# A graph network's first pass written out, its sums two steps behind, with a rearranged prologue

**Trace summary.** One profiled execution on the slowest core, in us unless ns is written; L12 is line 12 of the kernel. 1 busy time (PEld: TensorE's weight loads), 2 busy tenths in 40 slices (PEclk: granted clock), 3 DMA queues, 4 the chain that ended last, 5 costly groups with the idle time before them and its releaser, 6 DMA issues.

```text
span 2743.8 us, 65825 instructions
## 1 busy us (share of the span) xinstructions
PE 2157.4 (79%) x18911; PEld 1584.1 (58%) x18912; DVE 1773.0 (65%) x6022; ACT 1312.5 (48%) x3789; POOL 1893.5 (69%) x2644
## 2 busy tenths in 40 slices
PE   1877787777877887868878877888878878788786
PEld 1766676676555655545656555555655555555455
DVE  7887877779656555555566556555555566665568
ACT  2444444444545444444455445544445454554443
POOL 3665656567776777777777777777777777777740
PEclk9999989986667566676566567665565576665667
DMA  3766656651112221221222122122122122212101
GB/s 92 237 211 193 196 188 194 191 146 30 36 36 41 44 44 36 44 44 36 44 44 43 38 44 44 36 44 44 36 44 44 36 44 44 44 37 44 36 17 25
DMA packets 175708, 196.91 MB, mean 72 GB/s; under 512 B 95203, under 2 KB 97939, under 8 KB 173265
## 3 DMA queue, kind: packets, MB, share of 16 engines
q1 hardware_dynamic: 125078, 138.90, 18.3%
q0 software_dynamic: 50048, 51.35, 10.0%
HBM read 184.87 MB, written 5.25 MB: 69 GB/s over the span
## 4 chain that ended last, share of the span: by engine, by line
POOL 37%; issue 23%; PE 16%; DVE 13%; DMA 6%; DVEq 3%; ACT 1%; ACTq 0%; SPq 0%; POOLq 0%
POOL XS L527 37%; DMA XS<-x_dram,dst_bs 6%; PE psM L1365 3%; PE psS L1406 3%; PE psV L1365 3%; DVE XS L664 2%; DVE big L673 2%; PE psT L1360 1%; PE psN L1355 1%; DVE O L815 1%; DVEq L683 1%; DVEq L701 1%; PE psX L1355 1%; PE psN L1243 1%; DVE XS L756 1%
## 5 line engine op out<-in xcount | busy, mean ns | idle before, releaser
L527 POOL DMA_INDIRECT XS<-x_dram,dst_bs x1564 | 1490.6, 953 | 486.6 <-issue 447.7
L812 DVE SCALAR_TENSOR_TENSOR l_st<-l_st,alpha,rsum 64x1 f32 x782 | 169.4, 217 | 549.9 <-PE psM L1365 272.1
L1406 PE MATMUL psS<-XT,Ubuf 96*128 96x512 f32 x522 | 432.8, 926 | 17.1 <-ACT Ubuf L1093 16.8
L884 DVE TENSOR_REDUCE rmax<-psS 128x1 f32<-128x512 f32 x391 | 270.4, 692 | 42.8 <-issue 18.6
L1365 PEld LDWEIGHTS psV<-XS,PT 128*128 128x128 f32 x1568 | 294.1, 279 | 2.1 <-ACT PT L1142 1.6
L1365 PE MATMUL psV<-XS,PT 128*128 128x64 f32 x1568 | 292.9, 353 | 0.7 <-ACT PT L1142 0.7
L1365 PEld LDWEIGHTS psM<-XS,dst_bs 128*128 128x128 f32 x1560 | 291.7, 278 | 2.0 <-ACT dst_bs L1142 1.5
L1365 PE MATMUL psM<-XS,dst_bs 128*128 128x64 f32 x1560 | 290.7, 353 | 0.7 <-ACT dst_bs L1142 0.7
L1142 ACT COPY PT<-psT 128x512 f32<-128x512 f32 x196 | 114.9, 586 | 362.4 <-PE psT L1360 361.9
L1355 PEld LDWEIGHTS psN<-ident,XS 128*128 128x128 f32 x390 | 58.4, 186 | 377.3 <-issue 376.9
L1142 ACT COPY dst_bs<-psT 128x512 f32<-128x512 f32 x195 | 114.3, 586 | 334.8 <-PE psT L1360 333.8
(11 more groups left out here) (276 smaller groups left out, 4377.2 us busy)
## 6 DMA issues: line engine op xcount, KB each, us to landing
big<-in_edge_attr_2x SPq DMA_DIRECT2D x195, 512.0 KB, 4.2
big<-dst_turned SPq DMA_DIRECT2D x49, 512.0 KB
XS<-x_dram,dst_bs POOLq DMA_INDIRECT x1564, 2.4
O<-codes_dram SPq DMA_DIRECT2D x200, 6.0 KB
x_dram<-x SPq DMA_DIRECT2D x12, 128.0 KB, 1.9
out<-big SPq DMA_DIRECT2D x12, 128.0 KB
codes_dram<-O SPq DMA_DIRECT2D x3, 384.0 KB
big<-in_src SPq DMA_DIRECT2D x1, 768.0 KB
```

The lines of the kernel that those rows point to most:

```text
L527: pool.indirect_dma_start(xs(k, j), None, x1_dram, bass.IndirectOffsetOnAxis(ap=idx2[b % SB][:, k * CPP + j:k * CPP + j + 1], axis=0)).the ...
L812: dve.scalar_tensor_tensor(out=ls, in0=ls, scalar=al[half], in1=rs[half], op0=ALU.mult, op1=ALU.add)
L884: dve.tensor_reduce(rmax[:, q:q + 1], psSc[q][:, :], AX_X, ALU.max)
L1406: pe.matmul(psSc[1 - a][:, :], Ubuf[1 - a][:, :], XT[(J - 1) % 3][:, :], start=True, stop=True).then_inc(s_done, 1)
```

**Timings so far.**

| What | us |
|---|---|
| time, median of three (lowest to highest) | 2746.96 (2744.47 to 2753.01) |
| the profiled execution: time, and its span | 2745.98, 2743.8 |
| busy: TensorE, VectorE, ScalarE, GpSimd | 2157.4, 1773.0, 1312.5, 1893.5 |
| chain that ended last: GpSimd's indirect loads (second layer) | 37% of the span |
| waits, 60 to 600 us: VectorE's product (line 688), for "issue" | 54.7 in 85 waits, longest 5.1 |
| waits, 60 to 600 us: TensorE's sums, for GpSimd's product (line 450) | 51.0 in 88 (psM), 38.3 in 84 (psN) |
| one step of GpSimd, line 450 to the end of line 471 | 2.12 |
| VectorE's compare over the lanes (line 668) | 0.35 |

**Task.**

```python
zmax = jnp.max(z, axis=-1, keepdims=True)
q = GAMMA * zmax[src] * e1 + e0                 # e0, e1: 200000 x 64
sum_q = jax.ops.segment_sum(q, dst, num_segments=n)
sum_ac = jax.ops.segment_sum(e1, dst, num_segments=n)
z_new = BETA * z + (1.0 - BETA) * sum_q / (sum_ac + 1e-06)
deg = jax.ops.segment_sum(jnp.ones(dst.shape, dtype=z.dtype), dst, num_segments=n)
x = _layernorm(x + jnp.where(deg[:, None] > 0, z_new, z))
...
s = jnp.einsum('hef,hef->eh', Q[:, receiver], K[:, sender]) * scale   # second layer: attention
```

**Modification.** All 196 steps are written out. The window registers of VectorE and GpSimd are loaded for seven steps at once. TensorE's sums run two steps behind the lanes, and VectorE's additions three; `hz` and `near` get four buffers each; the distances stand ahead of the lanes in a step. The lane selector is laid out with the lanes innermost. In the prologue ScalarE clears `acc` and `present` and casts `dst`, GpSimd makes the squares of the codes, and the two large index loads no longer wait for VectorE. Small declarations, asserts and the last additions of a pass are left out here.

```diff
-    UN = 28
+    UN = NS
+    LG = 7
     HEAD = UN
     RQ = 7
     W = 24
@@ -49,6 +50,7 @@
     LANES = NB
     S2 = 8
     SB = 3
+    HB4 = 4
...
-        hz = [XS[:, k * SJ * 2 * W:(k + 1) * SJ * 2 * W].rearrange("p (j w) -> p j w", j=SJ) for k in range(3)]
-        hzX = hz[2]
+        hz = [XS[:, k * SJ * 2 * W:(k + 1) * SJ * 2 * W].rearrange("p (j w) -> p j w", j=SJ) for k in range(HB4)]
...
-        near = [dst_bs[:, k * CH:(k + 1) * CH].bitcast(BF16) for k in range(2)]
+        near = [t.bitcast(BF16) for t in (dst_bs[:, 0:CH], dst_bs[:, CH:2 * CH], XS[:, S2 * CPP * D - CH:S2 * CPP * D], dst_bs[:, 3 * CH:4 * CH])]
...
-        part = dst_bs[:, 3 * CH:3 * CH + 7 * W].bitcast(F32)
+        part2 = Pm[:, SJ * LANES:SJ * LANES + 4 * W]
+        part1 = PT[:, SJ * LANES:SJ * LANES + 2 * W]
...
+            sp.dma_start(src_raw[0:TM, :], src[0:TM * RE].rearrange("(a b) -> a b", b=RE)).then_inc(s_sall, 16)
+            sp.dma_start(dst_raw[0:TM, :], dst[0:TM * RE].rearrange("(a b) -> a b", b=RE)).then_inc(s_dall, 16)
             sp.wait_ge(s_init, 1)
-            load_words(src_raw, src, s_sall)
-            load_words(dst_raw, dst, s_dall)
+            load_rest(src_raw, src, s_sall)
+            load_rest(dst_raw, dst, s_dall)
...
-                    sp.wait_ge(seg_done, seg0 + (t - S1 + 3))
+                    sp.wait_ge(seg_done, seg0 + (t - S1 + 4))
...
-            pool.iota(lane_ids, [[1, LANES], [0, SJ]], base=0, channel_multiplier=0,
+            pool.iota(lane_ids, [[0, SJ], [1, LANES]], base=0, channel_multiplier=0,
...
-            pool.memset(acc, 0.0).then_inc(s_acc0, 1)
             pool.memset(ones[:, :], 1.0)
-            pool.wait_ge(s_coded, 144)
-            pool.wait_ge(s_rel, 1)
-            pool.memset(present, 0.0).then_inc(s_pres0, 1)
-
-            lo_p = [pool.alloc_register(f"low{q}") for q in range(4)]
+            pool.wait_ge(s_codes, 1)
+            pool.tensor_tensor(sq_a, row_a, row_a, ALU.mult)
+            pool.wait_ge(s_codes, 2)
+            pool.tensor_tensor(row_q, row_b, row_b, ALU.mult).then_inc(s_squares, 1)
+            pool.wait_ge(s_squares, 1)
+            pool.tensor_tensor(row_q, row_q, sq_a, ALU.add).then_inc(s_codes, 1)
+            pool.wait_ge(s_pres0, 1)
+
+            lo_p = [pool.alloc_register(f"low{q}") for q in range(2 * LG)]
...
-                hot4 = hz[k % 2].rearrange("p (h j) w -> p h j w", h=2)
+                h2 = part2.rearrange("p (h j w) -> p h j w", h=2, j=2)
+                h1 = part1.rearrange("p (h w) -> p h w", h=2)
+                hot4 = hz[k % HB4].rearrange("p (h j) w -> p h j w", h=2)
                 vv = pool.snap(pcc, min_val=1)
-                if k % 2 == 0:
-                    pool.load(lo_p, visits[0:1, bass.ds(t * 2, 4)])
-                oa, ob = (present[:, bass.ds(pool.snap(r, min_val=0, max_val=AN - W), W)] for r in lo_p[k % 2 * 2:k % 2 * 2 + 2])
+                if t % LG == 0:
+                    pool.load(lo_p, visits[0:1, t * 2:t * 2 + 2 * LG])
+                oa, ob = (present[:, bass.ds(pool.snap(r, min_val=0, max_val=AN - W), W)] for r in lo_p[t % LG * 2:t % LG * 2 + 2])
                 pool.wait_ge(hot_done, vv)
                 pool.wait_ge(zm_done, vv)
-                weighed(hz[k % 2], zm[k % 4]).then_inc(hz_done, 1)
+                weighed(hz[k % HB4], zm[k % 4]).then_inc(hz_done, 1)
...
-            for s, n in ((sel_done, 2), (hz_done, 1), (half_added, 2), (add_done, 3), (seg_done, 2), (deg_read, 2), (deg_done, 1), (s_pass, 1)):
+            for s, n in ((z_done, 4), (sel_done, 2), (hz_done, 2), (half_added, 3), (add_done, 4), (seg_done, 3), (deg_read, 2), (deg_done, 1), (s_pass, 1)):
...
-            link(dve.tensor_tensor(sq_a, row_a, row_a, ALU.mult))
-            link(dve.tensor_tensor(row_q, row_b, row_b, ALU.mult))
-            link(dve.tensor_tensor(row_q, row_q, sq_a, ALU.add))
-            dve.sem_inc(s_codes, 1)
-
-            dve.wait_ge(s_dall, 48)
-            link(dve.tensor_copy(dst_all, dst_raw))
+            dve.wait_ge(s_dcast, 1)
...
-                dve.tensor_tensor(hi_hot[q].rearrange("p (w j) -> p w j", j=SJ), lane_ids.rearrange("p (w j) -> p w j", j=SJ),
-                                  hi_col[:, bass.ds(t, 1), :].broadcast_to([P, LANES, SJ]), ALU.is_equal).then_inc(hi_done, 1)
+                dve.tensor_tensor(hi_hot[q].rearrange("p (j w) -> p j w", j=SJ), lane_ids.rearrange("p (j w) -> p j w", j=SJ),
+                                  hi_col[:, bass.ds(t, 1), :].rearrange("p s j -> p (s j)").unsqueeze(2).broadcast_to([P, SJ, LANES]), ALU.is_equal).then_inc(hi_done, 1)
...
-                sums_of = not (isinstance(t, int) and t < 2)
+                sums_of = not (isinstance(t, int) and t < 3)
                 vv = dve.snap(tc, min_val=1)
-                if sums_of and k % 2 == 0:
-                    dve.load(lo_d, visits[0:1, bass.ds(t * 2 - 4, 4)])
+                if sums_of and (t - 3) % LG == 0:
+                    dve.load(lo_d, visits[0:1, t * 2 - 6:t * 2 - 6 + 2 * LG])
                 if sums_of:
-                    la, lb = lows(k)
-                dve.wait_ge(z_done, vv)
+                    la, lb = lows(t - 3)
+                dve.wait_ge(z_done, vv + 4)
                 dve.wait_ge(hi_done, vv)
-                dve.tensor_tensor(picked[k % 2].rearrange("p (j w) -> p j w", j=SJ), psZ[k % 2][:, 0:SJ * LANES].rearrange("p (j w) -> p j w", j=SJ),
-                                  hi_hot[k % 2].rearrange("p (w j) -> p j w", j=SJ), ALU.mult).then_inc(sel_done, 1)
+                dve.tensor_tensor(picked[k % 2], psZ[k % 2][:, 0:SJ * LANES], hi_hot[k % 2], ALU.mult).then_inc(sel_done, 1)
                 dve.wait_ge(seg_done, vv)
                 dve.wait_ge(deg_read, vv)
-                hots(hz[k % 2][:, :, 0:W], rel_of(t)).then_inc(hot_done, 1)
+                hots(hz[k % HB4][:, :, 0:W], rel_of(t)).then_inc(hot_done, 1)
                 dve.wait_ge(hot_done, vv)
                 dve.tensor_reduce(zm[k % 4][:, :], picked[k % 2].rearrange("p (j w) -> p j w", j=SJ), AX_X, ALU.add).then_inc(zm_done, 1)
                 if sums_of:
-                    add_sums(la, psG[k % 2], 0).then_inc(half_added, 1)
+                    add_sums(la, psG[(k + 1) % 2], 0).then_inc(half_added, 1)
                 hi_hots(t + 1, (k + 1) % 2)
                 if sums_of:
                     dve.wait_ge(half_added, vv)
-                    add_sums(lb, psG[k % 2], 1).then_inc(add_done, 1)
+                    add_sums(lb, psG[(k + 1) % 2], 1).then_inc(add_done, 1)
...
+            act.wait_ge(s_zcol, 1)
+            act.copy(big[:, ta:ta + 2 * AN], zero[:, :].broadcast_to([P, 2 * AN])).then_inc(s_acc0, 1)
+            act.wait_ge(s_dall, 48)
+            act.copy(dst_all, dst_raw).then_inc(s_dcast, 1)
...
+            act.wait_ge(s_coded, 144)
+            act.wait_ge(s_dcast, 1)
+            act.copy(present, zero[:, :].broadcast_to([P, AN])).then_inc(s_pres0, 1)
             keep_columns(rel, s_relc, s_relT)
...
-                act.wait_ge(sel_done, vv)
+                act.wait_ge(z_done, vv)
                 for h in range(2):
-                    last = act.activation(near[k % 2][:, h * CH:(h + 1) * CH], psD[k % 2][h][:, :], ACT.Relu,
+                    last = act.activation(near[k % 4][:, h * CH:(h + 1) * CH], psD[k % 2][h][:, :], ACT.Relu,
...
-                pe.wait_ge(oh_done, vv)
-                pe.wait_ge(sel_done, vv)
-                lanes(k)
-                if not (isinstance(t, int) and t < 1):
-                    sums_step(k - 1, vv)
                 if k % 2 == 0:
                     u = (k + 2) // 2
                     nxt = pe.snap(vv + 1, min_val=1)
@@ -1274,6 +1279,11 @@
                         rows_of(u // 2)
                     pe.wait_ge(oh_done, nxt)
                     distances(u // 2 % RQ, u % 2)
+                pe.wait_ge(oh_done, vv)
+                pe.wait_ge(sel_done, vv)
+                lanes(k)
+                if not (isinstance(t, int) and t < 2):
+                    sums_step(k - 2, vv)
...
-                sums_step(NS - 1, pe.snap(pc, min_val=1))
+                left = pe.snap(pc, min_val=1)
+                sums_step(NS - 2, left)
+                sums_step(NS - 1, pe.snap(left + 1, min_val=1))
```

More of the change, by code:

```diff
@@ L58, in gnn_resnorm_kernel @@
     TP_ = NC // CPP
-    assert NS % UN == 0 and UN % S1 == 0 and UN % (4 * RQ) == 0 and 0 < TAIL <= P and (E - (NS - 1) * SC) % CPP == 0 and NC % CPP == 0
+    assert NS % UN == 0 and UN % S1 == 0 and UN % HB4 == 0 and NS % 2 == 0 and HEAD > 3 and HB4 * SJ * 2 * W + CH <= S2 * CPP * D and SJ * NB + 4 * W <= CH and UN % (4 * RQ) == 0 and 0 < TAIL <= P and (E - (NS - 1) * SC) % CPP == 0 and NC % CPP == 0
     assert NS * SC == EPAD and 2 * TP_ == NS and (NCH - H2) % U2 == 0 and NBL > SB and E - FULL * CH > 0 and (E - FULL * CH) % CPP == 0 and 2 * W <= D and TP_ % 16 == 2 and NS % 4 == 0
@@ L117, in gnn_resnorm_kernel @@
         eps = sb("eps", [P, 1])
+        zero = sb("zero", [P, 1])
```

(54 more changed lines are left out.)

**Effect.** Change in run time: +0.77%.

The changed kernel takes 2768.38 us (median of ten runs, 2763.62 to 2779.6) against 2749.18 us before (ten runs, 2744.47 to 2753.01). The ratio is 1.0077, 95% interval 1.0061 to 1.0093: slower by 0.8%. The profiled execution has a span of 2770.1 us against 2743.8 us.

What follows compares the result with a forecast made beforehand. VectorE's own work was put at about 2.27 us of a 2.74 us step, with TensorE and GpSimd leaving little below 2.2 us. Sum: 2747 - 86 (pass) - 10 (prologue) = 2651 us, 8 times in 10 between 2625 and 2695.

Steps and rivals of the forecast that it cites:

- a load every seven steps leaves less than 0.1 us a step: First layer's pass, VectorE: register loads add 0.27 us a step on average; loading every seven steps leaves under 0.1 us.
- The step of 2.3 us: First layer's pass: each of 196 steps falls from 2.74 to 2.3 us, saving 0.44 us a step, 86 us.
- The turns of the loop: First layer's pass: loop turns cost 0.2 us a step, some 5 us per 28 steps; writing the pass out removes them.
- The strongest way to a slower kernel: Written-out code fetched too slowly: every step waits about 0.6 us for instructions, giving about 2770 us; slower had chance 0.03.
- Lanes innermost: VectorE's step: contiguous product loses about 0.28 us from 0.87 us; the selector's compare grows from 0.35 to 0.56 us.
- The prologue: Ahead of the pass: stretched shift (4.92 us) and multiply (5.23 us) shrink, some given back; first distances about 10 us sooner.
- The rest of the program: After the first layer's pass: the second layer stays as it is, with no gain or loss counted.

**Why the prediction was wrong.**

It said 2651 us; 2768.38 us was measured, the other side of no change.

**What decided.** The main cause of the slower kernel is the loading of the window registers for seven steps at once. Fourteen words take 1.27 us when they begin at a multiple of four words and 3.17 us when they don't, which is every second time; four words took 0.32 to 0.34 us. VectorE and GpSimd each load at steps of their own, so each group of seven steps has two stalls. TensorE's sums, two steps behind the lanes, did not cover them: TensorE waited up to 3.5 us for its sums and then ran some steps at the lower clock. With all but the first load left out the pass took 467.5 us instead of 566.5, and the kernel 2665.94 us. With loads of four words for two steps, all else of the change kept, it took 2703.68 us. In the kernel before, loads for seven steps alone raised the time from 2750.92 to 2814.69 us. The place where a load begins was told apart from the number of words: sixteen words from multiples of four took 1.05 to 1.13 us, and the kernel 2704.29 us.

**The step that failed**: "a load every seven steps leaves less than 0.1 us a step". It took the 0.55 us of idle time ahead of VectorE's product as the price of one load, whatever its length (0.55 / 7 = 0.08 us a step). Measured on VectorE's sequencer: (1.32 + 3.18) / 2 = 2.25 us per load, 0.32 us a step, and the same again on GpSimd, whose load was not in the sum at all. Taking the loads out gave back (566.5 - 467.5) / 196 = 0.51 us a step. The durations of the four-word loads stood in the trace before, on the sequencers' rows and not on the engines'.

The Trainium skill, page "Runtime: NRT & Kernel Launch", section "Instruction fetch mechanics", puts a register load at about 200 ns per register even in bulk. The slow loads here come near it (3.17 us / 14 = 0.23 us); the others do not (0.32 us / 4 = 0.08 us, 1.05 us / 16 = 0.07 us), so here the price hangs on where the load begins, which the page does not say. The same page of the Trainium skill, section "The ~15µs preamble/postamble breakdown", tells of register loads from device memory. The tile read here lies in the on-chip memory, which may be part of the difference; no run shows it.

**The step of 2.3 us** was nearly right without the loads: 467.5 / 196 = 2.39 us. The prediction put GpSimd's operations at 2.12 us a step; with the loads out one round of them takes 2.30 to 2.42 us and the next follows without a gap, so GpSimd sets the step there. With four-word loads, which the prediction meant to save, 492.1 / 196 = 2.51 us is left.

**The turns of the loop** were put at some 5 us per 28 steps. In the trace before, TensorE stands, with no releaser named in the profile, at five places that lie 76 to 80 us, 28 steps, apart, each time ahead of the lanes and again within the sums that follow (waits from 60 to 600 us: total, times, longest):

```profile
PE psV L1234 <- issue: 18.1, 5, 5.3
...
PE psN L1243 <- issue: 5.7, 5, 1.5
```

That is 23.8 us, or 4.8 us a turn, before what the lower clock behind them costs. So the price of a turn was about right, but the prediction counted 0.2 us for each of 196 steps, 39 us, where the trace has five such stalls. The written-out pass without loads shows no TensorE wait for its sums of over 0.6 us: these stalls are gone, and the written-out code is fetched in time. The strongest way to a slower kernel that the prediction named, 0.6 us a step waiting for instructions, was the wrong one; that its time, about 2770 us, lies next to the 2768.38 us measured is chance.

**Lanes innermost**: the product was to lose 0.28 us and the compare to gain 0.21; measured 0.87 to 0.57 and 0.35 to 0.56 us. Both terms held. "VectorE: DVE Perf Modes" of the Trainium skill, section "What auto-detection actually checks", asks for 16-bit tensors with a step of 1 in the faster two-input mode; the compare's new operand, repeated innermost, has not, and the trace agrees (0.35 us before, 0.56 us after).

**The prologue** was to gain 10 us and gained 5.0. The two stretched operations shrank as forecast, by 3.7 and 5.1 us, and three others, standing behind GpSimd's products, stretched by 3.2, 3.4 and 3.8 us (5.13, 4.67 and 6.04 us against 1.97, 1.23 and 2.29). The prediction said that part would be given back and put no number to it. That these three are what halved the gain is read from the trace; no run tested the prologue by itself.

**The rest of the program** was to stay and took 5.2 us more in the profiled run; it was 2142.6 to 2153.2 us in the experiments too, with no change made there. The reason is not settled, and it is small beside the 99 us that the loads cost in the pass.

**What to carry to other kernels.**

A register load is work on the engine's sequencer, and the engine stands meanwhile. Read its duration from the sequencer's rows, times the number of loads, before grouping loads: fewer loads were not less time here, 28 x 2.26 us against 97 x 0.34 us. Let groups begin at multiples of four words, and end there too, even if a few words are read in vain: sixteen words took less time than fourteen. A stall that looks like slow instructions ("issue") and comes back every seven steps is to be held against what the program does every seven steps.

**What the runs showed of the hardware.**

- Loads of consecutive words into the registers of VectorE and GpSimd: four words 0.32 to 0.34 us (medians) and sixteen words 1.05 to 1.13 us from multiples of four words; fourteen words 1.27 to 1.34 us there, and 3.16 to 3.20 us from two words further on.
- In the changed kernel each wait of TensorE of 3.1 to 3.5 us ahead of its sums was followed by two to four steps at the lower level of its clock (32 sums in 1.50 to 1.95 us instead of 1.14; granted clock 0.50 from 252.1 to 260.4 us, after a wait of 3.54 us). Clock from 280 to 350 us: 0.78 with fourteen-word loads, 0.95 with sixteen aligned, 1.00 with four words and with none.
- Operations of VectorE on 98 x 2048 elements that met an operation of GpSimd on a tile of the same size took 4.67 to 6.04 us instead of 1.23 to 2.29 us. They ended 1.08 to 2.15 us after GpSimd's, close to their own undisturbed lengths.
